# A two-heads-per-product weight fold, a reordered first stage, and a plan whose rules change every 36 steps

### What does this kernel compute?

```python
def attn(x):                                   # B=8, L=1024, D=256, H=16, HD=64, latent 64
    q = jnp.einsum('bld,dhk->blhk', x, Wq)
    latent = jnp.einsum('bld,dc->blc', x, Wkv_down)
    k = jnp.einsum('blc,chk->blhk', latent, Wk_up)
    v = jnp.einsum('blc,chk->blhk', latent, Wv_up)
    a = jnp.einsum('bqhd,bkhd->bhqk', q, k) / jnp.sqrt(64.)
    a = softmax(jnp.where(causal, a, neg_inf))
    y = jnp.einsum('bhqk,bkhd->bqhd', a, v)
    return jnp.einsum('bqhd,hdo->bqo', y, Wout)

xn = layernorm(x)                              # eps 1e-5
out = x + attn(xn) + jnp.tanh(xn @ weight @ aux1 @ aux2 + bias)
```

### What does the change do?

In the first stage each 64-row pair of products of fold wqk becomes one 128-row product: the transposed Wk_up is laid out as a block-diagonal pair of heads in a zeroed slot of the probabilities, so that eight products of 128 columns replace sixteen of 64 per half. Wk_up is loaded and turned before Wq, and the fold starts on each bank once that has been copied. The copies of the turned other weights move from ScalarE to VectorE; maxima of unit 0, the folds of the other weights, KN and the split of wvo are placed in another order and in other banks. In the plan, the constants of `Order` (batch size 8, lead of the maxima 14, patience 1.5, slack 100, delay before O 600 and before R 300) become a row of a table, one per stretch of 36 steps.

```diff
+SEGMENT = 36
+RULES = [                                 # batch, lead, soon, patience, slack, O later, R later
+    (7, 11, 0, 1.5, 300, 600, 0),
+    (7, 11, 0, 1.5, 300, 600, 0),
+    (10, 11, 0, 1.0, -300, 2000, 800),
+    (10, 11, 0, 1.0, -300, 2000, 800),
+    (10, 11, 0, 1.0, -300, 2000, 0),
+    (10, 11, 0, 2.5, -300, 2000, 0),
+    (10, 11, 0, 2.5, -300, 2000, 300),
+    (10, 11, 0, 2.5, -300, 2000, 300),
+    (6, 15, 0, 1.0, -300, 2000, 300),
+    (10, 11, 0, 2.5, 300, 2000, 800),
+    (10, 11, 0, 2.5, 300, 2000, 0),
+    (4, 9, 0, 1.0, 0, 1200, 0),
+    (7, 9, 0, 1.0, 0, 1200, 0),
+    (10, 11, 0, 0.5, 0, 600, 300),
+    (10, 11, 0, 0.5, 0, 2000, 300),
+    (10, 11, 0, 0.5, 0, 600, 300),
+]
...
-            if n >= BATCH or (n and (ends or blocked) ):
+            if n >= batch or (n and (ends or blocked) ):
                 self.place_pvs(n)
...
-            idle_act = self.free["ACT"] < now + 100
+            idle_act = self.free["ACT"] < now + slack
             late = max(due, key=lambda c: step - c[1], default=None)
-            if late and (not st or step - late[1] > 1.5 or not idle_act):
+            if late and (not st or step - late[1] > patience or not idle_act):
...
-    plan += [("LN4", (0, k)) for k in range(2)] + [("W", "turn wq"), ("W", "turn wk")]
+    plan += [("LN4", (0, k)) for k in range(2)] + [("W", "turn wk"), ("W", "turn wq")]
...
-    plan += [*two_parts("Q", (0, 0)), ("QL", (0, 0)), *two_parts("Q", (0, 1)), ("KN", 0), ("QD", (0, 0))]
+    plan += [*two_parts("Q", (0, 0)), ("QL", (0, 0)), *two_parts("Q", (0, 1)), ("QD", (0, 0))]
     maxima = [("MAX", c) for u in range(AHEAD) for c in max_chunks(u)]
-    plan += [("W", "turn others"), ("W", "fold aux"), *maxima[:2], ("QL", (0, 1)), ("QD", (0, 1)), maxima[2]]
-    plan += [("W", "fold wvo"), *maxima[3:6], ("W", "fold wff"), *maxima[6:]]
-    plan += [("Q0", (1, 0)), ("MT", 0), ("Q", (1, 0)), *two_parts("Q", (1, 1))]
+    plan += [("W", "turn others"), ("KN", 0), ("QL", (0, 1)), ("QD", (0, 1)), *maxima[:2]]
+    plan += [("W", "fold aux"), *maxima[2:5], ("W", "fold wvo"), *maxima[5:], ("W", "fold wff")]
+    plan += [("MT", 0), ("W", "split wvo"), *two_parts("Q", (1, 0)), *two_parts("Q", (1, 1))]
...
+            nc.gpsimd.memset(probs[:, 8, :], 0.0).then_inc(consts_made, 1)
...
-                for g in range(2):
-                    r = g * HD
-                    for j in range(HEADS // 2):
-                        last = nc.tensor.matmul(
-                            wq_banks[2 * c + g][:, j * LATENT:(j + 1) * LATENT],
-                            wqT[r:r + HD, j, c * P:(c + 1) * P], wkT[r:r + HD, j, :],
-                            start=True, stop=True)
-                    last.then_inc(w_full, 1)
+                for j in range(HEADS // 2):
+                    if c == 0 and j % 2 == 0:
+                        pe.wait_ge(w_copied, 3 + j // 2)
+                    last = nc.tensor.matmul(wq_banks[2 * c + j // 4][:, j % 4 * P:(j % 4 + 1) * P],
+                                            wqT[:, j, c * P:(c + 1) * P], wk_pairs[:, j, :],
+                                            start=True, stop=True)
+                    if j % 4 == 3:
+                        last.then_inc(w_full, 1)
```

More of the change, by code:

```diff
@@ L102 @@
 LANDING = {"Q": 3500, "MT": 2300, "X": 7000, "XA": 5000, "RG": 3200, "RO": 2200, "RB": 4600}
-LATER = {"O": 600, "R": 300, "MT": 300, "Q": 300}
+LATER = {"MT": 300, "Q": 300}
 WIDTHS = {"PV": 32, "R": 32}
 INTO_PAIRS, INTO_QUADS, OUT_OF_TILES = 155, 100, 205
-BATCH = 8
-SOON = 0
 RING = 3
 F_AT = (1, 4, 8, 11, 15, 18, 29, 32)
-LEAD = 14
+SEGMENT = 36
[17 more added lines that the diff above has]
+]
 class Order:
@@ L131, in __init__ @@
         self.max_at = list(itertools.accumulate([c[3] / (OCTET * P) for c in self.maxima],
-                                                initial=sum(block_of(u) + 1 for u in range(AHEAD)) - LEAD))
+                                                initial=sum(block_of(u) + 1 for u in range(AHEAD))))
         self.multiplied, self.down = {}, {(n, j) for n in range(2) for j in range(2)}
@@ L138, in __init__ @@
                   for n in range(BLOCKS)]
+        self.soon = 0
         self.xa_ready = {g: 0.0 for g in range(RING)}
@@ L153, in p0_items, with rule @@
         return out
+    def rule(self):
+        return RULES[min(self.n_st // (2 * SEGMENT), len(RULES) - 1)]
     def run(self, engine, ready, times):
@@ L248, in choices @@
         out = []
-        now = self.n_st / 2
+        now, lead, o_later = self.n_st / 2, self.rule()[1], self.rule()[5]
         if self.n_st < 2 * len(self.steps):
@@ L262, in choices @@
                 if q is not None:
-                    out.append((max(q + LATER["Q"], self.earliest("MAX")), self.max_at[self.n_max], self.place_max))
+                    out.append((max(q + LATER["Q"], self.earliest("MAX")), self.max_at[self.n_max] - lead, self.place_max))
         if "P1" in self.open:
@@ L272, in choices @@
                 at, u = self.outs[0]
-                out.append((max(self.normal[u] + LATER["O"], bank), at, self.place_o))
+                out.append((max(self.normal[u] + o_later, bank), at, self.place_o))
             if self.n_f < len(self.f):
@@ L323, in place_st @@
         if g == 1 and s == block_of(u):
-            self.sums.append((self.masked[-1] + LATER["R"], u))
+            self.sums.append((self.masked[-1] + self.rule()[6], u))
     def place_max(self, ready):
@@ L430, in pv_batch @@
             u, s = self.steps[t]
-            if self.pv_ready(t) > at + SOON:
+            if self.pv_ready(t) > at + self.soon:
                 break
@@ L434, in pv_batch @@
                 fresh += 1
-                if sum(self.bank_free[b] <= at + SOON for b in HOMES["Y"]) < fresh:
+                if sum(self.bank_free[b] <= at + self.soon for b in HOMES["Y"]) < fresh:
                     break
@@ L460, in place_pvs @@
         self.n_pv += n
-        while self.sum_ready() <= self.free["PE"] + SOON:
+        while self.sum_ready() <= self.free["PE"] + self.soon:
             self.place_r(self.sum_ready())
@@ L477, in build @@
             self.flush()
+            batch, _, self.soon, patience, slack = self.rule()[:5]
             now, step = self.free["PE"], self.n_st / 2
@@ L497, in build @@
                 break
-            usable = [c for c in found if c[0] <= now + SOON]
+            usable = [c for c in found if c[0] <= now + self.soon]
             due = [c for c in usable if c[1] is not None and c[1] <= step]
             st = [c for c in usable if c[1] is None]
-            idle_act = self.free["ACT"] < now + 100
+            idle_act = self.free["ACT"] < now + slack
             late = max(due, key=lambda c: step - c[1], default=None)
-            if late and (not st or step - late[1] > 1.5 or not idle_act):
+            if late and (not st or step - late[1] > patience or not idle_act):
                 pick = late
@@ L546, in first_plan @@
         plan += [*two_parts("K", (0, side)), ("KL", (0, side))]
-    plan += [*two_parts("Q", (0, 0)), ("QL", (0, 0)), *two_parts("Q", (0, 1)), ("KN", 0), ("QD", (0, 0))]
+    plan += [*two_parts("Q", (0, 0)), ("QL", (0, 0)), *two_parts("Q", (0, 1)), ("QD", (0, 0))]
     maxima = [("MAX", c) for u in range(AHEAD) for c in max_chunks(u)]
-    plan += [("W", "turn others"), ("W", "fold aux"), *maxima[:2], ("QL", (0, 1)), ("QD", (0, 1)), maxima[2]]
-    plan += [("W", "fold wvo"), *maxima[3:6], ("W", "fold wff"), *maxima[6:]]
-    plan += [("Q0", (1, 0)), ("MT", 0), ("Q", (1, 0)), *two_parts("Q", (1, 1))]
+    plan += [("W", "turn others"), ("KN", 0), ("QL", (0, 1)), ("QD", (0, 1)), *maxima[:2]]
+    plan += [("W", "fold aux"), *maxima[2:5], ("W", "fold wvo"), *maxima[5:], ("W", "fold wff")]
+    plan += [("MT", 0), ("W", "split wvo"), *two_parts("Q", (1, 0)), *two_parts("Q", (1, 1))]
     plan += [("QL", (1, 0)), ("QD", (1, 0)), ("XA", 0), ("XA", 1), ("XA", 2)]
-    plan += [("W", "split wvo"), ("QL", (1, 1)), ("QD", (1, 1))]
+    plan += [("QL", (1, 1)), ("QD", (1, 1))]
     bank, n_p0, n_max = {}, 0, 0
@@ L559, in first_plan @@
         elif kind == "MAX":
-            bank[kind, key] = 2 + n_max % 3
+            bank[kind, key] = 4 - n_max % 3
             n_max += 1
@@ L670, in build @@
         w_split = sem("w_split")
+        w_turned = sem("w_turned")
         x_loaded = [sem(f"x_loaded{i}") for i in range(2)]
@@ L717, in build @@
         acc_flat = probs[:, 6:8, :].rearrange("p a n -> p (a n)")
-        wkT = acc_flat[:, 0:512].rearrange("p (j n) -> p j n", n=LATENT)
+        wk_pairs = probs[:, 8, :].rearrange("p (j n) -> p j n", n=2 * LATENT)
         wvT = acc_flat[:, 512:1024].rearrange("p (j n) -> p j n", n=LATENT)
@@ L752, in load_all @@
                 (x_in[:, 4:8, :], x_rows(0, 1), x_loaded[1]),
+                (wk_in, Wk_up.rearrange("c h k -> c (h k)"), wk_loaded),
                 (wq_in, Wq.rearrange("(c p) h k -> p c (h k)", p=P), wq_loaded),
```

(45 more changed lines are left out.)

### What does the profiler show before the change?

One profiled execution on the slowest core, in us unless ns is written; L12 is line 12 of the kernel. 1 busy time (PEld: TensorE's weight loads), 2 busy tenths in 40 slices (PEclk: granted clock), 3 DMA queues, 4 the chain that ended last, 5 costly groups with the idle time before them and its releaser, 6 DMA issues.

```text
span 1975.7 us, 38820 instructions
## 1 busy us (share of the span) xinstructions
PE 1948.6 (99%) x13568; PEld 1322.7 (67%) x13568; DVE 1372.7 (69%) x3623; ACT 1148.9 (58%) x2203; POOL 1450.7 (73%) x1276
## 2 busy tenths in 40 slices
PE   9999999999999999999999999999999999999997
PEld 7666666667666666766666666766676766766754
DVE  4778666786577867677676875868667786676642
ACT  4565565565566665656565565555665655655652
POOL 0577678886877867877778876877768777787882
PEclk8999999999999999999999999999999999999999
DMA  3222121212222212122122222122221221212210
GB/s 111 71 66 57 47 61 47 80 52 52 55 60 76 63 42 60 52 80 53 44 62 62 71 61 52 45 62 67 60 70 48 75 51 47 66 49 55 60 42 20
DMA packets 117599, 116.50 MB, mean 59 GB/s; under 512 B 24092, under 2 KB 100764, under 8 KB 117404
## 3 DMA queue, kind: packets, MB, share of 16 engines
q1 hardware_dynamic: 117404, 114.02, 21.7%
HBM read 53.67 MB, written 8.91 MB: 32 GB/s over the span
## 4 chain that ended last, share of the span: by engine, by line
PE 89%; DVE 4%; issue 3%; ACT 2%; POOL 1%; DMA 1%; POOLq 0%; ACTq 0%; SPq 0%; DVEq 0%
PE ps L1044 23%; PE ps L969 21%; PE ps L1062 14%; PE ps L1026 13%; PE ps L1029 12%; PE ps L1089 3%; DVE split_lo L1339 2%; POOL p_sum L1464 1%; PE ps L1075 1%; PE ps L1121 1%; DMA q_hi<-q_hi 1%; ACT probs L1199 1%; PE ps L839 0%; ACT q_hi L1269 0%; PE ps L1002 0%
## 5 line engine op out<-in xcount | busy, mean ns | idle before, releaser
L1464 POOL TENSOR_TENSOR p_sum<-p_sum,probs 128x512 f32<-128x512 f32 x660 | 845.9, 1309 | 132.0 <-ACT probs L1199 130.7
L1199 ACT ACTIVATE probs<-ps 128x512 f32<-128x512 f32 x1152 | 662.9, 598 | 308.6 <-PE ps L1029 292.2
L1299 DVE CUSTOM_DVE_ANT_0 ps<-ps,causal 128x512 f32<-128x512 f32 (+4 forms) x1024 | 520.1, 527 | 228.8 <-PE ps L1062 221.8
L1044 PE MATMUL ps<-probs,latent 128*32 128x512 f32 x4608 | 516.2, 594 | 0.0
L1062 PE MATMUL ps<-k_hilo,q_hi 128*128 128x512 f32 (+4 forms) x1536 | 471.3, 356 | 3.7 <-DMA q_hi<-q_hi 1.7
L1026 PE MATMUL ps<-q_hi,k_hilo 128*128 128x512 f32 x1152 | 470.1, 408 | 4.9 <-DVE wff_lo L936 1.9
L1029 PE MATMUL ps<-q_lo,k_ones 65*128 65x512 f32 x1152 | 457.1, 397 | 0.0
L1304 DVE TENSOR_REDUCE maxima<-ps 128x1 f32<-128x512 f32 (+1 forms) x512 | 326.2, 637 | 165.0 <-PE ps L1062 161.4
L1464 POOL TENSOR_TENSOR p_sum<-probs 128x512 f32<-128x512 f32 x222 | 288.7, 1318 | 128.2 <-ACT probs L1199 122.9
L1044 PEld LDWEIGHTS ps<-probs,latent 128*32 128x32 f32 x4608 | 139.7, 110 | 316.9 <-issue 312.2
L1062 PEld LDWEIGHTS ps<-k_hilo,q_hi 128*128 128x128 f32 x1536 | 279.3, 189 | 100.2 <-issue 25.5
(11 more groups left out here) (108 smaller groups left out, 2270.8 us busy)
## 6 DMA issues: line engine op xcount, KB each, us to landing
q_hi<-q_hi SPq DMA_DIRECT2D x256, 128.0 KB, 2.4
norm<-recips SPq DMA_DIRECT2D x254, 128.0 KB, 3.0
q_lo<-q_lo SPq DMA_DIRECT2D x128, 128.0 KB, 2.4
x_in<-in_L_attn_x_bld SPq DMA_DIRECT2D x16, 512.0 KB, 5.0
acc<-in_L_attn_x_bld SPq DMA_DIRECT2D x32, 256.0 KB, 3.1
out_x<-acc SPq DMA_DIRECT2D x64, 128.0 KB, 1.7
q_lo<-rows SPq DMA_DIRECT2D x128, 4.0 KB
rows<-norm SPq DMA_DIRECT2D x127, 4.0 KB
```

The source lines that it names most:

```text
L1044: last = nc.tensor.matmul(y_bank[row:row + WIDTH, :], latent[par][:, key_block(unit, s), half:half + WIDTH], probs[:, t % PT_SLOTS, g * BA ...
L1199: nc.scalar.activation(probs[:, t % PT_SLOTS, g * BANK:(g + 1) * BANK], ps[:, bank_of[kind, key], :], ACT.Exp).then_inc(exp_done, 1)
L1299: nc.vector.tensor_tensor_reduce(bank, bank, causal[:, BANK - w:BANK], 1.0, LOWEST, ALU.add, ALU.max, maxima[:, unit % 4, h, 0:1]).then_in ...
L1464: nc.gpsimd.tensor_tensor(sums, other, probs[:, slot, part], ALU.add).then_inc(pool_done, 1)
```

### What were the times without the change?

| | before |
|---|---|
| median of three runs | 1976.43 us |
| profiled execution | 1977.45 us, span 1975.7 us |
| TensorE (PE) busy | 1948.6 us, 99% |
| GpSimd (POOL) busy | 1450.7 us, 73% |
| VectorE (DVE) busy | 1372.7 us, 69% |
| ScalarE (ACT) busy | 1148.9 us, 58% |
| first 60 us: TensorE busy | 51.85 us |
| granted TensorE clock, 20 to 30 us | 0.62 |

### Did it help?

The edit saved 1.0% of the run time.

The changed kernel takes 1955.42 us (median; 1954.9 to 1958.95) against 1978.45 us for the kernel before in the same comparison. The ratio is 0.9897 with a 95% interval of 0.9874 to 0.992, so the change is worth 20.4 us (15.8 to 24.9).

The account below looks back on a forecast made before the run. TensorE was taken to bound the kernel, busy 1948.6 of 1975.7 us. From 1976.4 us, 7 for the first stage and 6 for the plan were subtracted, giving 1963.4, stated as 1964 us; range 1955 to 1973 us.

Parts of the forecast that it names:

- Both terms: First stage: about 7 us less from the fold and waits; plan: 6 us less from fewer visits to the narrow tiles.
- 2 or 3 us of waits: First stage, 30 to 60 us: copies moved to VectorE and the new order return this from 8 us of TensorE idling.
- The step on the fold itself: First stage, fold wqk: half as many products at near the same 0.21 us each, 4.5 to 6 us less.
- The bound: First stage: keys cannot start before VectorE splits the last transposed input at 19.7 us, capping the fold's gain near 4.7 us.
- The step on the plan: Attention body: batches of up to 10 cut visits to narrow tiles from some 95 to 75, at 0.3 us each: 6 us less.
- The way to the other side: Attention body: batches of ten fill all slots, TensorE waits about 0.5 us per visit, costing 37 us: 2000 us; chance of slower 0.05.

### Why the range held, and which reasons of the prediction did not

The prediction said 1964 us, 12.4 less than before, 7 from the first stage and 6 from the plan, in a range of 1955 to 1973; the kernel took 1955.42 us, 20.4 less (15.8 to 24.9) in the paired comparison. Both terms were too small, and the time lies only 0.4 us inside the range: that it held at all is in part luck.

**The main cause is the first stage.** With the old plan kept, it alone gave 16.0 us (12.5 to 19.6), and the first score product (ST) of the attention starts at 40.64 us instead of 55.18 in the profiles. The prediction gave it 7 us. It counted the fold of Wq with Wk_up, at most 4.7 us since the key projection behind it has another bound, and 2 or 3 us of waits. Ahead of the keys the gain was 5.1 us, near that bound; behind them it was 9.5 us, for two reasons. The prediction did not count what the low TensorE clock did to the work of that stage other than the fold, and it took too little of the waits: it put TensorE's idle time between 30 and 60 us at 8 us, which is that of the whole first 60 (51.86 busy). Between 30 and 60 it is 6.3 us, 5.1 of them ahead of the first ST, and 4.6 of these came back. Before, the granted clock was 0.53 from 17 to 28 us and 0.57 from 34 to 42 us; after, it was 1.00 up to the first ST. The 14.5 us of the two profiles split as follows, from the rows:

- the clock, about 7 us: the second half of the fold took 6.29 us, where the same products at full clock took 3.39 (2.9 us); the keys and first projections 7.2 instead of 5.8 us (1.4); the fold of aux 3.51 instead of 1.89 us (1.6); the transposes ahead of it 3.0 instead of 1.7 us (1.3);
- the form of the fold at full clock, 2.9 us by its rows (2 x 3.39 against 2 x 1.95); put back alone in the changed kernel it moved the first ST by 2.4 us;
- fewer waits between the keys and the first ST, about 4.6 us: 5.1 before (1.9, 1.9, 0.7 and 0.7), 0.5 after;
- against these, a fold that starts 0.5 us later (13.97 instead of 13.51 us) and a new wait of 0.8 us ahead of the keys, for VectorE's split. Small differences make up the rest.

**The step on the fold itself held.** The prediction said that half as many products, each of twice the columns, would keep the price of one, 0.21 us: sixteen of them in 6.7 us at full clock became eight in 1.95 us, 0.24 us each. It also said that the keys could not start before VectorE had split the last input, at 19.7 us. They started at 19.35, behind that very split, which itself ended 0.5 us earlier than before, and so 5.1 us earlier than before. The bound named the right wait, but it capped only the part ahead of the keys, and two thirds of the stage's gain lie behind them.

**What kept the clock up.** Before, it fell twice, and the two falls have to be kept apart. The second came at the end of a wait of 1.9 us for ScalarE. Timeline and windows of the kernel before:

```profile
34.52 1.11 PE L814 MATMUL ps<-ident,p_sum 64*128 64x64 f32 x8 [1.89 <-ACTq L1263]
```

```profile
32.00:36.00 4.00, 2.12 (x16) 1.89 (x16) 0.69 (x1) 2.72 (x6) 0.00 (x0) 0.81 0.58 135
36.00:40.00 4.00, 3.31 (x12) 2.64 (x11) 0.00 (x0) 1.47 (x3) 0.00 (x0) 0.50 0.13 29
```

All five traces with the old order have this wait, and in all five the clock is down to 0.50 within 1 us of its end, also in the kernel with the new fold alone (0.50 from 28 to 32 us), where the first ST came at 48.35 us, 6.8 us of the 14.5. None of the three with the new order has the wait, and none has the fall. The new order, with the copies that moved from ScalarE to VectorE, is thus what removed this one. The first fall, at about 17 us, came in all four traces with both the old fold and the old order (16.5 to 21.7 us), and neither in the kernel with the new fold alone nor with the 64-row products put back into the changed kernel, where the clock stayed at 1.00 through the first stage and only 2.4 us were lost. So the rival reason, that the 64-row form alone pulls the clock down, does not hold, and either change was enough to keep the clock up there, on one trace each. The Trainium skill ("TensorE: Matmul & The Clock Gate", section "HAM oscillation — how this bites in real kernels") ties the lower clock to idle gaps of TensorE. The second fall is of that kind, though the waits in the skill's own example are longer than 1.9 us; the first came behind a stretch that the records of TensorE cover whole (4.00 of 4 us from 13 to 17). Why it fell there stays open.

**The step on the plan failed.** The prediction gave the table 6 us because batches of up to ten would cut the visits to the narrow tiles from some 95 to 75. The old plan has 102 and the new one 108. What was seen of the price of a visit was right: 0.33 us from the last wide product to the first PV again, where wide products follow each other every 0.23. The Trainium skill says the same in words, that a change of tiling mode drains TensorE ("TensorEngine Tiling (Array Packing)", section "Key Properties"), and the traces agree, with about 0.1 us on the way in, and about 0.3 us for a whole visit in the kernel before. The number of visits was assumed from the limit in the table. But, counted by running the class Order of both kernels, the limit ended only 33 of the old plan's 100 batches and 20 of the new one's 106; the others were placed below it, because no ST could be placed or nothing else could start. The new plan has one batch of ten, and the old one, with its limit of eight, has five. By visits alone the new plan would be 2 us slower.

**Where the plan's gain is.** The new table alone, in the old first stage, was 8.9 us faster (5.9 to 11.9); in its trace 3.1 us of this lie ahead of the first ST, where nothing was changed and the clock happened to stay up longer. That the term of 6 us came near is luck. The first 1008 of 1152 STs take the same time with either plan (1670.0 and 1669.9 us). The difference shows in the last 144 STs (231.1 against 228.3 us) and behind the last narrow product (19.5 against 15.3 us). That end has one serial round fewer, a split on ScalarE, one on VectorE and twelve products of TensorE, because one unit's output product moved forward to where other work covers it. Part of the 4.2 us is the clock, granted at 0.82 in that end before and 0.89 after; in the kernel with the new fold alone, which has the old plan and 0.91 there, the end took 18.7 us, so that the round itself is worth an estimated 3.4 us. This gain is not the work of the last rows alone: with only the last two rows new the kernel was 5.9 us slower (2.2 to 9.7), and with only the first thirteen new it gained nothing (ratio 0.9999). Each row works on the order that the rows before it have left. Which of the constants makes the difference was not separated, and why the stretch of the last 144 STs is shorter was not shown.

**The way to the other side did not happen.** The prediction feared that batches filling all ten slots would leave TensorE waiting about 0.5 us at each visit. In the changed kernel TensorE's waits between 60 and 1940 us sum to 7.7 us, and the probabilities account for 0.8 of them.

### What carries over to other kernels?

Read the granted clock beside the busy share, above all in a short first stage: TensorE was "100% busy" from 17 to 28 us before, at half speed, and the same products went through at about twice the rate where the clock held (3.39 instead of 6.29 us). When a scheduler's constant changes, count the batches that the new order really has before pricing them; the limit is not the size. And look at what is left behind the last big stage: work that runs there one piece after the other is paid in full, here an estimated 3 to 4 us for one unit.

### What did the runs show of the hardware that was not expected?

The clock falls at different times in the same instructions. With the same old first stage it was down from about 17 us in the kernel before, but in the run with only the new plan it stayed at 1.00 until 20 us, so that the second half of the fold took 3.39 us there instead of 6.29 and the first ST came at 52.07 us instead of 55.18. Windows of the run with only the new plan:

```profile
17.00:20.00 3.00, 3.00 (x30) 2.83 (x31) 1.93 (x3) 1.73 (x4) 0.00 (x0) 1.00 0.08 24
20.00:24.00 4.00, 4.00 (x19) 3.36 (x19) 1.38 (x2) 1.29 (x3) 0.00 (x0) 0.71 0.00 0
24.00:28.00 4.00, 4.00 (x26) 3.65 (x25) 1.39 (x2) 2.69 (x6) 0.00 (x0) 0.86 0.00 0
```

Some 3 to 5 us of any two profiles' difference can come from this. Over the four traces with both parts of the old first stage unchanged (fold and order), the first ST started between 52.07 and 56.73 us; over the two with both parts new, at 40.64 and 41.45 us. The gain of the stage stands clear of it.
